# Q kept in SBUF through its stage and stored by query tile, K stored by key block, the bias as one row, the weight casts spread anew

**Profile.** One profiled execution on the slowest core, in us unless ns is written; L12 is line 12 of the kernel. 1 busy time (PEld: TensorE's weight loads), 2 busy tenths in 40 slices (PEclk: granted clock), 3 DMA queues, 4 the chain that ended last, 5 costly groups with the idle time before them and its releaser, 6 DMA issues.

```text
span 3210.3 us, 34986 instructions; the slowest of 8 cores (3171.4 to 3210.3 us)
## 1 busy us (share of the span) xinstructions
PE 2693.0 (84%) x13610; PEld 1256.3 (39%) x13610; DVE 695.1 (22%) x1146; ACT 412.4 (13%) x631; POOL 409.8 (13%) x476
## 2 busy tenths in 40 slices
PE   2999977999999298866964999999939896588887
PEld 1444433444444143333421544445514342244443
DVE  3320111121100022212211222222201111244333
ACT  2441111000000011101100111111101111000000
POOL 1000100000000000000001333333212221011111
PEclk9999988999999699988986999999969898799998
DMA  9721999976659969999988537263287887544444
GB/s 216 198 96 40 138 150 150 139 108 96 158 79 117 137 126 129 166 165 133 158 163 285 202 107 254 93 225 130 68 248 235 272 241 258 165 172 173 176 177 157
DMA packets 146799, 521.70 MB, mean 163 GB/s; under 512 B 69968, under 2 KB 86608, under 8 KB 115920
## 3 DMA queue, kind: packets, MB, share of 16 engines
q0 software_dynamic: 58752, 322.56, 50.7%
q1 hardware_dynamic: 69456, 180.13, 16.7%
q10 hardware_dynamic: 18432, 16.79, 1.7%
HBM read 925.39 MB, written 210.50 MB: 354 GB/s over the span
## 4 chain that ended last, share of the span: by engine, by line
PE 68%; DMA 21%; another core or an unknown queue 4%; SPq 2%; DVE 2%; DVEq 1%; issue 1%; ACT 0%; POOL 0%; ACTq 0%; POOLq 0%
PE ps L470 22%; PE ps L499 7%; PE ps L324 7%; PE ps L367 7%; PE ps L389 7%; DMA q_d<-qev 6%; PE ps L403 5%; PE ps L427 5%; DMA wgu<-gu_d,widx 3%; DMA acc_d<-xt 3%; DMA wdn<-dn_d,didx 3%; PE ps L344 3%; PE ps L516 2%; SPq L1139 2%; DMA aTl<-aT_d 2%
## 5 line engine op out<-in xcount | busy, mean ns | idle before, releaser
L470 PE MATMUL ps<-wgu,hT 128*128 128x512 bf16 x2496 | 562.0, 384 | 52.6 <-DMA wgu<-gu_d,widx 52.6
L470 PEld LDWEIGHTS ps<-wgu,hT 128*128 128x128 bf16 x2496 | 242.9, 99 | 338.4 <-issue 68.8
L499 PE MATMUL ps<-wdn,aTl 128*128 128x512 bf16 x1248 | 289.9, 397 | 99.1 <-DMA wdn<-dn_d,didx 61.0
L403 PE MATMUL ps<-kT,qb 128*128 128x512 bf16 x1024 | 237.8, 393 | 152.1 <-DMA qb<-q_d 148.6
L344 PE MATMUL ps<-xnT,wch 128*128 128x512 bf16 x1024 | 239.5, 397 | 38.3 <-ACT qev L839 33.6
L427 PE MATMUL ps<-vv,pT 128*128 128x512 bf16 x1024 | 225.2, 381 | 13.2 <-DVE xt L739 12.3
L470 PE MATMUL ps<-sgu,hT 128*128 128x512 bf16 x1024 | 230.0, 381 | 1.8 <-DVE hT L757 1.8
L324 PE MATMUL ps<-xnT,wk 128*128 128x512 bf16 x1024 | 225.1, 381 | 7.5 <-ACT xnT L832 7.5
L499 PEld LDWEIGHTS ps<-wdn,aTl 128*128 128x128 bf16 x1248 | 125.8, 101 | 262.9 <-issue 128.9
L767 DVE TENSOR_TENSOR ab<-sil,ps 128x512 bf16<-128x512 bf16 x110 | 75.6, 687 | 702.3 <-PE ps L470 683.1
L367 PE MATMUL ps<-wout,wch 128*128 128x512 bf16 x1024 | 221.3, 379 | 0.9 <-DVE wvo L703 0.9
(11 more groups left out here) (127 smaller groups left out, 1605.6 us busy)
## 6 DMA issues: line engine op xcount, KB each, us to landing
gu_d<-w_gu POOLq DMA_DIRECT2D x64, 1024.0 KB, 18.3
y_d<-yb SPq DMA_DIRECT2D x39, 1024.0 KB
dn_d<-w_dn POOLq DMA_DIRECT2D x32, 1024.0 KB, 26.8
xch<-x SPq DMA_DIRECT2D x16, 1024.0 KB, 19.7
xt<-x SPq DMA_DIRECT2D x16, 1024.0 KB, 8.2
acc_d<-xt SPq DMA_DIRECT2D x16, 1024.0 KB, 12.5
acct<-acc_d SPq DMA_DIRECT2D x16, 1024.0 KB, 6.3
out<-acct SPq DMA_DIRECT2D x16, 1024.0 KB, 4.1
```

What stands on the lines that cost most here:

```text
L403: last = te.matmul(ps[kt][:, :], qb[i % 3][:, hc * 128:(hc + 1) * 128], kT[:, hc * T + kt * 512:hc * T + (kt + 1) * 512], start=(hc == 0), ...
L470: last = te.matmul(ps[j][:, :], hT[n % 2][:, dc * 128:(dc + 1) * 128], w[:, dc * 512:(dc + 1) * 512], start=(dc == 0), stop=(dc == ND - 1))
L499: last = te.matmul(ps[n % 4][:, :], aTl[r % 4][:, fc * 128:(fc + 1) * 128], wdn[b][:, (oc // 2) * 8192 + fc * 1024 + (oc % 2) * 512: (oc / ...
```

**Starting point.**

| | before |
|---|---|
| time, median of 3 runs | 3213.53 us (3212.45 to 3247.42) |
| time of the profiled execution | 3211.88 us |
| its span, slowest core (core 1) | 3210.3 us |
| spans of the 8 cores | 3171.4 to 3210.3 us |
| TensorE matmul busy | 2693.0 us (84%) |
| mean granted TensorE clock of core 1 | 0.929 |
| DMA bytes, mean rate | 521.70 MB, 163 GB/s |
| DMA packets, and those under 512 B | 146799, 69968 |

**Computes.**

```python
xn = layernorm(x)                                   # 2048 x 2048 per core
q, k, v = split(xn @ w_qkv.T + b_qkv)
attn = softmax(q @ k.T / sqrt(2048)) @ v @ w_out.T + b_out     # one head, all keys
ht = rmsnorm(xn) * rms_w
w = top2(softmax(ht @ router_w))                    # 8 experts, renormalised
moe = sum_e w[e] * ((silu(ht @ w_gate[e]) * (ht @ w_up[e])) @ w_down[e])
sh = (silu(ht @ sw_gate) * (ht @ sw_up)) @ sw_down
out = x + attn + moe + sh
```

**Modification.**

- Q no longer goes through eight eviction buffers. ScalarE writes all of it into a 64 KB per partition buffer in SBUF, ordered by query tile; when all 64 groups are out of PSUM, SyncE stores it in 16 transfers of one query tile, 4 KB per partition, at most four under way. The loads of a query tile are then 4 KB runs where they were 256 B runs; their buffers move, so that the first three are loaded during the V stage.
- K is stored by key block of 512 keys (still 1 KB per partition and store) and loaded in four transfers of 16 KB per partition.
- The bias is computed as one row, written to HBM and loaded broadcast to 128 partitions.
- Of the 96 cast copies (1 MB written each), 8 go into the K stage, where none was; 31 instead of 29 into Q and wvo, 24 as before into V, 33 instead of 43 into attention, where they are paced over 13 query tiles instead of 15.
- Three of the sixteen output-weight loads come later. The small router tiles move in SBUF, and the 32 permutation matmuls run two per group in columns 5 to 8 of Q instead of one per group in columns 6 to 13.
- Gate/up weights of the first slot are loaded block by block as the last query tile has done with each key block.

The core of the diff:

```diff
     o_out = nc.dram_tensor("out", [T, D], F32, kind="ExternalOutput").ap()
     scratch = lambda n, sh, dt: nc.dram_tensor(n, sh, dt).ap()
     d_h = scratch("h_d", [T, D], BF16)
-    d_q = scratch("q_d", [ND, 128, T], BF16)
-    d_k = scratch("k_d", [ND, 128, T], BF16)
+    d_q = scratch("q_d", [NT, 128, D], BF16)
+    d_k = scratch("k_d", [4, 128, ND * 512], BF16)
     d_gu = scratch("gu_d", [NE * 4 * 128, 8192], BF16)
     d_dn = scratch("dn_d", [NE * 2 * 128, 8192], BF16)
     d_aT = scratch("aT_d", [NS, 128, FF], BF16)
     d_y = scratch("y_d", [NS * 128, D], F32)
+    d_bias = scratch("bias_d", [1, D], F32)
     d_acc = scratch("acc_d", [T, D], F32)
     pp = np.arange(128)
...
     wk = at("wk", [128, ND * D], BF16, C)
-    qev = [at(f"qev{i}", [128, 512], BF16, C + KB * i) for i in range(8)]
+    qall = at("qall", [128, NT * D], BF16, C)
     wvo = at("wvo", [128, ND * D], BF16, C)
-    co = [C + 8 * KB]
+    co = [B + 52 * KB]
 
     def temp(name, cols, dt):
...
-    qb = [at(f"qb{i}", [128, ND * 128], BF16, C + 4 * KB * i) for i in range(3)]
+    assert co[0] <= B + 64 * KB
+    qb = [at(f"qb{i}", [128, ND * 128], BF16, X + 4 * KB * i) for i in range(3)]
     pb = [at(f"pb{i}", [128, T], BF16, C + 12 * KB + 4 * KB * i) for i in range(2)]
     pT = [at(f"pT{i}", [128, NT * 128], BF16, C + 20 * KB + 4 * KB * i) for i in range(2)]
     xt = [at(f"xt{i}", [128, D], F32, C + 28 * KB + 8 * KB * i) for i in range(3)]
     wch = [at(f"wch{i}", [128, D], BF16, X + 4 * KB * i) for i in range(3)]
-    biasb = at("biasb", [128, D], F32, X)
+    biasr = at("biasr", [1, D], F32, X + 4 * KB)
+    biasb = at("biasb", [128, D], F32, C)
     ident = keep("ident", 128, BF16)
...
-                        n = (fc - 6) * 4 + tg
-                        te.wait_ge(s_onehot, n + 1)
-                        te.matmul(ps[7][:, 256:336], oneB[n % 4][:, :], oneA[n % 4][:, :],
-                                  start=(n == 0), stop=(n == 31)).then_inc(s_perm, 1)
+                    if fc >= 5 and fc < 9:
+                        for n in range(((fc - 5) * 4 + tg) * 2, ((fc - 5) * 4 + tg) * 2 + 2):
+                            te.wait_ge(s_onehot, n + 1)
+                            te.matmul(ps[7][:, 256:336], oneB[n % 4][:, :], oneA[n % 4][:, :],
+                                      start=(n == 0), stop=(n == 31)).then_inc(s_perm, 1)
                 if fc == 2:
                     te.wait_ge(s_rsel, 1)
...
                         if i == 0 and oc == 0:
-                            te.wait_ge(s_wo, 16 * ND)
+                            if o == 0:
+                                te.wait_ge(s_wo, 16 * 13)
+                            if o == 13:
+                                te.wait_ge(s_wo2, 16 * 3)
                         last = te.matmul(ps[g % 6][:, :], wch[c % 3][:, o * 128:(o + 1) * 128],
                                          wout[:, o * D + oc * 512:o * D + (oc + 1) * 512],
...
                 for o in range(ND):
-                    last = te.matmul(ps[g % 6][:, :], bvb[:, o:o + 1].broadcast_to([128, 128]),
+                    last = te.matmul(ps[g % 6][0:1, :], bvb[:, o:o + 1],
                                      wout[:, o * D + oc * 512:o * D + (oc + 1) * 512],
                                      start=(o == 0), stop=(o == ND - 1))
...
                 for kt in (2 * half, 2 * half + 1):
                     if i:
                         te.wait_ge(s_exp, 2 * (i - 1) + half + 1)
+                    else:
+                        te.wait_ge(s_kT[kt], 16)
                     for hc in range(ND):
                         last = te.matmul(ps[kt][:, :], qb[i % 3][:, hc * 128:(hc + 1) * 128],
-                                         kT[:, hc * T + kt * 512:hc * T + (kt + 1) * 512],
+                                         kT[:, kt * 8192 + hc * 512:kt * 8192 + (hc + 1) * 512],
                                          start=(hc == 0), stop=(hc == ND - 1))
-                last.then_inc(s_smm, 1)
+                    last.then_inc(s_smm, 1)
 
             def p_transpose(i):
...
+            for k in range(8):
+                ve.wait_ge(s_kst[k], 16 * 8)
             ve.wait_ge(s_iota, 16)
             ve.wait_ge(s_rmm, 1)
...
             ve.drain().then_inc(s_idx, 1)
 
-            for k in range(8):
-                ve.wait_ge(s_kst[k], 16 * 16)
             for i in range(ND):
+                ve.wait_ge(s_qst[i % 4], 16 * (i // 4 + 1))
                 for oc in range(4):
                     g = 128 + i * 4 + oc
...
                 ve.wait_ge(s_mm, g + 1)
-                ve.tensor_tensor(biasb[:, oc * 512:(oc + 1) * 512], ps[g % 6][:, :],
-                                 biasb[:, oc * 512:(oc + 1) * 512], op=ALU.add).then_inc(s_evd, 1)
+                ve.tensor_tensor(biasr[:, oc * 512:(oc + 1) * 512], ps[g % 6][0:1, :],
+                                 biasr[:, oc * 512:(oc + 1) * 512], op=ALU.add).then_inc(s_evd, 1)
             for tc in range(NT):
                 ve.wait_ge(s_vmm, tc + 1)
...
+                if i == 0:
+                    ve.wait_ge(s_bb, 16)
                 ve.tensor_tensor(xt[i % 3][:, :], xt[i % 3][:, :], biasb[:, :], op=ALU.add).then_inc(s_acc, 1)
 
...
                     sc.activation(xnT[:, tc * D + half * 1024:tc * D + (half + 1) * 1024], psb[6 + half],
                                   AF.Copy).then_inc(s_lnev, 1)
 
-            def kq_evac(g, buf, col):
+            def k_evac(g):
                 sc.wait_ge(s_mm, g + 1)
                 if g >= 8:
                     sc.wait_ge(s_kst[g % 8], 16 * (g // 8))
-                sc.activation(buf[g % 8][:, :], ps[g % 6][:, :], AF.Identity,
-                              bias=bqk[:, col:col + 1]).then_inc(s_eva, 1)
-
-            def kq_store(g, buf, dst):
+                sc.activation(kev[g % 8][:, :], ps[g % 6][:, :], AF.Identity,
+                              bias=bqk[:, 16 + g % ND:17 + g % ND]).then_inc(s_eva, 1)
+
+            def k_store(g):
                 sc.wait_ge(s_eva, g + 1)
-                sc.dma_start(out=dst, in_=buf[g % 8][:, :]).then_inc(s_kst[g % 8], 16)
-
-            def k_dst(g):
-                return d_k[g % ND, :, (g // ND) * 512:(g // ND + 1) * 512]
-
-            def q_dst(g):
-                return d_q[(g - 64) // 4, :, (g % 4) * 512:(g % 4 + 1) * 512]
+                sc.dma_start(out=d_k[g // ND, :, (g % ND) * 512:(g % ND + 1) * 512],
+                             in_=kev[g % 8][:, :]).then_inc(s_kst[g % 8], 16)
+
+            def q_evac(g):
+                fc, tg = (g - 64) // 4, g % 4
+                sc.wait_ge(s_mm, g + 1)
+                sc.activation(qall[:, :].rearrange("p (i fc q) -> p i fc q", i=NT, fc=ND)[:, 4 * tg:4 * tg + 4, fc, :],
+                              ps[g % 6][:, :].rearrange("p (i q) -> p i q", i=4), AF.Identity,
+                              bias=bqk[:, fc:fc + 1]).then_inc(s_eva, 1)
 
             sc.wait_ge(s_small, 48)
...
+                        k_evac(g)
                         if g:
-                            kq_store(g - 1, kev, k_dst(g - 1))
+                            k_store(g - 1)
                     if tg < 3:
                         ln_evac(nt)
-            kq_store(63, kev, k_dst(63))
+            k_store(63)
             for g in range(64, 128):
                 if g == 68:
                     sc.wait_ge(s_rlg, 1)
                     sc.activation(pr[:, :], lg[:, :], AF.Exp).then_inc(s_rex, 1)
-                kq_evac(g, qev, (g - 64) // 4)
-                if g > 64:
-                    kq_store(g - 1, qev, q_dst(g - 1))
-            kq_store(127, qev, q_dst(127))
+                q_evac(g)
             for tc in range(NT):
                 sc.wait_ge(s_vmm, tc + 1)
...
 
+            for fc in range(ND):
+                gp.dma_start(out=wk[:, fc * D:(fc + 1) * D], in_=i_wk[fc, :, :]).then_inc(s_wk[fc], 16)
+            gp.dma_start(out=bvb[:, :], in_=i_bv).then_inc(s_bv, 16)
             for c in range(3):
                 chunk(c)
+            for g in (16, 24, 32, 40, 48, 52, 56, 60):
+                gp.wait_ge(s_mm, g + 1)
+                stage_step(1)
             for c in range(3, 32):
                 if c == 4:
...
                         gp.dma_start(out=wout[:, o * D:(o + 1) * D], in_=i_wo[o, :, :]).then_inc(s_wo, 16)
                 chunk(c)
-                stage_step(1)
+                if c == 14:
+                    gp.wait_ge(s_idx, 1)
+                    for o in range(13, ND):
+                        gp.dma_start(out=wout[:, o * D:(o + 1) * D], in_=i_wo[o, :, :]).then_inc(s_wo2, 16)
+                if c < 14 or c > 16:
+                    stage_step(1)
+                if c > 16 and c % 3 == 0:
+                    stage_step(1)
             for tc in range(NT):
                 gp.wait_ge(s_vmm, tc + 1)
-                stage_step(1 if tc < 8 else 2)
-            for i in range(NT):
-                gp.wait_ge(s_pvmm, 4 * i + 1)
-                while done[0] < 96 and done[0] < 53 + 3 * (i + 1):
```

(93 more changed lines are left out.)

**Outcome.** Faster: a run takes 4.4% less time than it did.

The changed kernel takes 3079.73 us (median of four) against 3212.99 us. The ratio is 0.9557, with a 95% interval of 0.9484 to 0.9629: 4.4% faster. Runs in which the cores of one die were granted a lower clock than the others, one of these four among them, are left out of every ratio and range here; the other three took 3074.54 to 3080.49 us.

A forecast was written before the change was run, and what follows sets the result against it. The prediction took TensorE as the engine with the work, standing still for Q while short runs and queued stores kept the DMA engines full. Terms -155 - 25 - 10 + 5 = -185 gave about 3028 us, between 2990 and 3085.

The forecast's parts named there:

- the largest term: Attention: would give back 155 us of 148.6 us of Q waits plus 12.3 us of late x.
- all new waits: K stage and first wvo evictions: K stores and x loads among eight copies, and late Q stores, cost about 5 us.
- the price of the 256-byte runs: Attention: full DMA engines move only 112 to 121 GB/s because of short Q loads and stores queued behind casts.
- the lateness of x: Attention: x arrives 12.3 us late behind a store blocking SyncE's queue; mostly goes away, a few short waits stay.
- The strongest objection: Attention: casts fill the DMA engines; gain 35 us, new K and Q waits take 10, about 3189 us; within 2%: 0.05.
- The Q stage, forecast -25 us: Q stage: gives back 25 of 33.6 us of waits for evictions whose buffers wait for their stores.
- The 10 us for a warmer clock: Colder stretches after idling, clock 0.62 to 0.88, go with the waits, worth about 10 us.
- New waits in the K stage: K stage: K stores and x loads wait among the eight copies, part of about 5 us of new waits.

**Why the prediction was right in its number and wrong in its mechanism.**

The forecast was 3028 us, between 2990 and 3085; the kernel takes 3079.7. Direction and range held, the range only by its upper end, and the largest term had the wrong cause. That the total stayed in the range is luck: attention gave 60 us less than forecast and the wvo stage, where the value and output weights are multiplied, took back 39.4 us where all new waits were put at 5, while the Q stage gave 22 us more and gate/up 26.5 us that nobody had forecast.

**The main cause is the new pace of the weight copies.** While the copies run, attention lasts as long as its DMA traffic needs, and the change takes ten of its 43 copies of expert weights (float32 to bf16, HBM to HBM, 1 MB written) out of it. With that pace alone in the old kernel, attention fell from 648.6 to 549.1 us (mean of the cores) and the kernel to 0.9668 of its time, of 0.9557 for the whole change. With ten copies added back to the changed kernel, attention was at 648.2 us again. With the old pace put back into the changed kernel it was at 630.7 us, so all the rest of the change was worth 17.9 us there under that pace; how much of that the long runs of Q are was not tested.

**Attention, forecast -155 us for the long runs of Q; measured -94.9, and not for that reason.** The step that failed was to read a DMA share of 1.00 at 112 to 121 GB/s, beside 0.60 at 109 GB/s in another stage, as "the price of the 256-byte runs". With the short loads put back into the changed kernel attention grew by 6.6 us, and the engines moved 155.1 GB/s against 154.5. The kernel before held the counter-example, in 40 us near the end of the V stage, where no Q is moved and nearly all the bytes are those of the copies (core 1; DMA share and GB/s last):

```profile
1000.00:1040.00 40.00, 40.00 (x187) 18.19 (x186) 3.86 (x6) 3.26 (x6) 2.92 (x6) 1.00 0.96 106
```

The copies alone bring the share to 0.96 at 106 GB/s there, with not one load of Q under way. TensorE's wait of 148.6 us bore the name of Q because the Q load was what came last out of a full set of engines. With Q out of the way, the wait took another name: x and the bias, 84.8 us. The forecast also expected the lateness of x to go away (12.3 us); it grew, for that reason.

The Trainium skill says, in "DMA: Bandwidth & Descriptors", Specifications, that runs under 512 B fall short of the line rate. This case shows 13 loads of 2048 such runs costing 6.6 us of 560 in a stage whose engines were full of copies. The rule did not decide this case.

**The strongest objection, forecast at 3189 us ("the casts, not the short runs, fill the DMA engines"), was the right mechanism with the wrong size.** It priced ten copies at 10/43 of the Q wait, 35 us. They are worth 94.5 us (ten added to the changed kernel) to 99.5 us (the new pace in the old kernel). The error was to share one wait out over all 43 copies: where the engines set the length, every copy taken away takes its whole time with it, here 9.5 us. That holds only as long as they set it: a query tile without waits takes 28.52 us, and 16 of them 456 us, and no number of copies taken out brings attention below that.

The Trainium skill's "HBM Reference", Specifications (TRN2), gives about 358 GB/s per core with both cores of a pair streaming; an estimate by that page is 3.15 MB / 358 GB/s = 8.8 us per copy. The measured 9.45 us is near it. The profile's own mean over the whole span, 354 GB/s before and 369 after, shows that the figure is no strict ceiling here. No run here had a core alone, so whether HBM or the engines set the price stays open.

**The Q stage, forecast -25 us; measured -47.0, and given back one stage later.** Here the mechanism, evictions that wait for their stores, was right. Without the stores the stage came down to 236.0 us; with the new cast pace alone it stayed at 283.7 us, so the gain belongs to the rest of the change, and the wait that went is the one for stores (33.6 us). But the stores, 8 MB, went into the wvo stage, and so did five extra casts; the stage went from 236.2 to 275.6 us where the forecast had 5 us for new waits in all. The Q stores with the old casts cost 8.8 us there, the new casts without the Q stores 12.0, both together 39.4; with the five casts moved to the K stage and the stores kept the stage was at 236.1 us. The forecast read that the engines' share in the wvo stage was 0.60, and did not add up what the change put there.

**Gate/up, not forecast at all: -26.5 us.** The first gate/up loads wait for all copies. The last copy was issued at 1661 us before and at 1467 us after, so the loads ran under the last query tile and the wait for them fell from 52.6 to 17.1 us. With the old pace put back it was 54.2 us, and with the new pace alone in the old kernel the stage was 24.4 us shorter.

**The small terms.** The 10 us for a warmer clock were not measured by themselves: core 1's granted clock rose from 0.929 to 0.944 and its matmul busy time fell by 11.3 us, which is inside the sums of the stages. New waits in the K stage did not come (315.2 us against 315.5).

The 7.8 us gained from the end of gate/up to the first shared matmul, a stretch that no part of the diff touches, were not looked into; the other kernels, none of which changed it, lie between 398.8 and 404.9 us there, so they may be scatter.

**What to carry to other kernels.**

A wait names the transfer that landed last, not the traffic that made it late. When the engines are full, add up the bytes that a stage asks for, both sides of every copy, and ask which of them could be moved at a time when the engines idle: eight copies cost nothing in the K stage, where the share was 0.15 from 200 to 315 us before, and one costs 9.5 us in attention. Price such work by taking some away or adding some, since the wait of one name moves to the next when that name is removed.

**What the runs showed of the hardware.**

- Short runs were nearly free under load: 32768 more packets under 512 B, with 33 copies in attention, left the rate there at 155.1 GB/s against 154.5 and cost 6.6 us.
- A copy from HBM to HBM that casts float32 to bf16, 1 MB written, costs 9.45 us when the engines are full, 333 GB/s counting its reads and writes. The same engines moved 194 GB/s at a share of 0.56 once the copies had ended. With nearly nothing but copies under way the share was 0.96 at 106 GB/s, as the column counts them. A share near 1 with a low rate was here the mark of the casting copies, not of short runs.
- A broadcast load of 1 MB out of one 8 KB row took 116.4 us behind three loads of x and 38.2 us ahead of them; the four landed in the order in which they were asked for, either way.
